# Expert weights in pair-wise pieces of 256 KB, four routing tiles and other step orders in an attention + expert-FFN kernel

### Which function is being tuned?

```python
x = L0_attn_x                                   # (4, 512, 256)
xn = _layernorm(x)
# attention on xn: 16 heads of 16, one k and one v head, rotary on q and k
qkv = xn @ w_attn                               # (256, 288)
q = q * cos + _rotate_half(q) * sin; k = k * cos + _rotate_half(k) * sin
attn = softmax(q @ k.T * hd ** -0.5); att = (attn @ v) @ w_out
# experts on xn: 32 experts of width 96, top 8 of 32, weights normalised
w = softmax(xn @ gate_kernel); w8, chosen = top_k(w, 8); w8 /= w8.sum()
ffn = sum over the chosen e of w8[e] * ((silu(xn @ gate_proj[e]) * (xn @ up_proj[e])) @ down_proj[e])
return x + att + ffn
```

### What was edited?

Chunks are now 8 experts x 16 hidden values, and a piece holds exactly the two chunks of one pair: 36 pieces of 256 KB in place of 24 of 384 KB, in 12 slots of split pieces and 11 of raw ones. Four shuffles with two columns of weights each replace eight. The other rows of the sequence (x_other) and the rotary table (cs) are transferred ahead of all expert pieces. ScalarE converts the projection weights and the token tiles ahead of piece 0. Five warm matmuls each stand behind the two token transposes. The lists of all engines are new. The cut diff has the start of each list; the end of TensorE's list is `("oT", 0), ("PV", 3), ("down", 18), ("out", 0), ("down", 19), ("turn", 1), ("down", 20), ("down", 21), ("oT", 1), ("down", 22), ("down", 23), ("out", 1)`, where before `("out", 1)` stood ahead of `("down", 23)`.

```diff
@@ -30,20 +30,20 @@
 VW = 32
 QH = 4
 QUADS = H // QH
-GE = P // VW
+GE = 8
+ER = P // GE
 NG = E // GE
-GR = GE * M // P
-NCH = NG * GR
-NPAIR = NCH // 2
-PIECE = DC * GR * P
+GP = M // ER // 2
+NPAIR = NG * GP
+PIECE = DC * 2 * P
 GATE, UP, DOWN = range(3)
-PIECES = 3 * NG
-SLOTS = 8
-RAWS = 6
+PIECES = 3 * NPAIR
+SLOTS = 12
+RAWS = 11
 RINGS = 2
 FBANKS = 3
 GBUF, HBUF = 3, 3
-WARM = (18, 10)
+WARM = (18, 10, 5, 5)
 LN_BLOCKS = ((0, 1), (1, 2), (2, 4))
 QPARTS = (slice(0, QH), slice(QH, H))
 FIXED = 8
...
 STEPS = {
-    "sp": [("x", 0), ("x", 1), ("w",), ("load", 0), ("x_other",), ("load", 1), ("cs",), ("load", 2), ("load", 3),
-           ("load", 4), ("load", 5), ("wo",), ("load", 6), ("load", 7), ("load", 8), ("load", 9), ("load", 10),
+    "sp": [("x", 0), ("x", 1), ("w",), ("x_other",), ("cs",), ("load", 0), ("load", 1), ("load", 3), ("load", 4),
+           ("load", 2), ("load", 5), ("load", 6), ("load", 7), ("load", 8), ("load", 9), ("load", 10), ("wo",),
...
-    "pe": [("warm", 0), ("warm", 1), ("xT", 0), ("xT", 1), ("proj", 0), ("proj", 1), ("gate", 0), ("xT_other",),
-           ("up", 0), ("kvo",), ("gate", 1), ("up", 1), ("T1", 0), ("wq",), ("gate", 2), ("kT",), ("up", 2), ("S", 0, 3),
-           ("S", 0, 0), ("gate", 3), ("S", 0, 1), ("down", 0), ("T1", 1), ("down", 1), ("S", 0, 2), ("down", 2),
...
+    "pe": [("warm", 0), ("warm", 1), ("xT", 0), ("warm", 2), ("xT", 1), ("warm", 3), ("proj", 0), ("proj", 1),
+           ("gate", 0), ("up", 0), ("gate", 1), ("xT_other",), ("up", 1), ("kvo",), ("wq",), ("gate", 2), ("T1", 0),
+           ("up", 2), ("gate", 3), ("kT",), ("T1", 1), ("up", 3), ("S", 0, 0), ("S", 0, 2), ("down", 0), ("gate", 4),
...
-    "act": [("hi", 0), ("w_hi",), ("x_hi", 0), ("x_hi", 1), ("hi", 1), ("hi", 2), ("take", "proj", 0), ("take", "proj", 1),
-           ("hi", 3), ("hi", 4), ("x_other",), ("router_exp", 0), ("router_exp", 1), ("tanh", 0), ("q_hi", 0),
-           ("take", "kvo"), ("tanh", 1), ("hi", 6), ("hi", 8), ("take", "wq"), ("take", "T1", 0), ("q_hi", 1),
...
+    "act": [("w_hi",), ("x_hi", 0), ("x_hi", 1), ("hi", 0), ("hi", 1), ("hi", 3), ("take", "proj", 0), ("take", "proj", 1),
+           ("tanh", 0), ("hi", 4), ("router_exp", 0), ("router_exp", 1), ("hi", 6), ("q_hi", 0), ("tanh", 1),
+           ("x_other",), ("hi", 2), ("hi", 8), ("hi", 7), ("hi", 5), ("take", "kvo"), ("hi", 10), ("take", "wq"),
...
-    "dve": [("stats", 0), ("mean", 0), ("stats", 1), ("mean", 1), ("xn", 0), ("xn", 1), ("stats", 2), ("stats", 3),
-           ("x_lo", 0), ("mean", 2), ("x_lo", 1), ("lo", 0), ("lo", 1), ("lo", 2), ("xn_other",), ("logits",), ("lo", 3),
-           ("rope_q_sum", 0), ("lo", 4), ("sg", 0), ("chosen",), ("gu", 0), ("rope_k",), ("weights", 0), ("rope_k_sum",),
...
+    "dve": [("stats", 0), ("mean", 0), ("stats", 1), ("mean", 1), ("xn", 0), ("xn", 1), ("stats", 2), ("x_lo", 0),
+           ("stats", 3), ("x_lo", 1), ("mean", 2), ("lo", 0), ("lo", 1), ("xn_other",), ("lo", 3), ("logits",), ("sg", 0),
+           ("lo", 4), ("rope_q_sum", 0), ("chosen",), ("gu", 0), ("sg", 1), ("weights", 0), ("lo", 6), ("weights", 1),
...
-    "pool": [("rstd", 0), ("rstd", 1), ("w_lo",), ("rstd", 2), ("rope_q", 0), ("rope_q", 1), ("lo", 6), ("h_lo", 0),
-           ("h_lo", 1), ("lo", 5), ("lo", 7), ("lo", 9), ("v",), ("lo", 10), ("lo", 8), ("h_lo", 2), ("hid", 3),
...
+    "pool": [("rstd", 0), ("rstd", 1), ("w_lo",), ("rstd", 2), ("rope_q", 0), ("rope_q", 1), ("lo", 9), ("h_lo", 0), ("v",),
+           ("lo", 5), ("h_lo", 1), ("lo", 13), ("hid", 2), ("lo", 8), ("lo", 15), ("h_lo", 2), ("hid", 3), ("lo", 18),
...
@@ -240,8 +244,8 @@
         def piece(tile, k):
 
             if k % 3 == DOWN:
-                return tile[:, k % SLOTS, :].rearrange("p (r d) -> p r d", r=GR)
-            return tile[:, k % SLOTS, :].rearrange("p (c r j) -> p c r j", c=DC, r=GR)
+                return tile[:, k % SLOTS, :].rearrange("p (r d) -> p r d", r=2)
+            return tile[:, k % SLOTS, :].rearrange("p (c r j) -> p c r j", c=DC, r=2)
 
         def lo_semaphore(k):
 
@@ -277,13 +281,13 @@
         def weigh(eng, on, j, done):
 
             eng.wait_ge(gu_done, j + 1)
-            first, second = 2 * j // GR, (2 * j + 1) // GR
-            eng.wait_ge(shuffle_done, max(SHUFFLE_COUNT[first], SHUFFLE_COUNT[second]))
+            group = j // GP
+            eng.wait_ge(shuffle_done, SHUFFLE_COUNT[group])
             if j >= 2:
 
                 eng.wait_ge(hhi_done, j - 1)
                 eng.wait_ge(*hlo_semaphore(j - 2))
-            weights = wb[:, first:first + 1, :].to_broadcast([P, 2, TOK]) if first == second else wb[:, first:second + 1, :]
+            weights = wb[:, group:group + 1, :].to_broadcast([P, 2, TOK])
             on.tensor_tensor(hid[:, j % 2], gu[:, j % GBUF], weights, ALU.mult).then_inc(done, 1)
 
         def split_hidden(eng, on, j, done):
@@ -380,12 +384,11 @@
                     act.wait_ge(raw_in[k % RAWS], 16 * (k // RAWS + 1))
                     if k >= SLOTS:
 
-                        group, kind = divmod(k - SLOTS, 3)
-                        chunk = GR * group + GR - 1
+                        j, kind = divmod(k - SLOTS, 3)
                         if kind == DOWN:
-                            act.wait_ge(acc_done, acc_count("down", chunk))
+                            act.wait_ge(acc_done, acc_count("down", 2 * j + 1))
                         else:
-                            act.wait_ge((gate_full, up_full)[kind], chunk // 2 + 1)
+                            act.wait_ge((gate_full, up_full)[kind], j + 1)
                     nc.scalar.activation(e_hi[:, k % SLOTS, :], raw[:, k % RAWS, :], ACT.Copy).then_inc(hi_done, 1)
                 elif name == "x_hi":
                     b = at[0]
@@ -520,13 +523,14 @@
                     dve.wait_ge(zero_done, 2)
                     for b in range(OB):
 
-                        nc.vector.tensor_scalar(wgt[:, b, :].rearrange("p (i g) -> p i g", i=GE)[:, :, 0:NG],
-                                                sel[:, b, :].rearrange("p (g i) -> p i g", i=GE), nrec[:, b:b + 1], None, ALU.mult
-                                                ).then_inc(wgt_done, 1)
+                        columns = wgt[:, b, :].rearrange("p (i n) -> p i n", i=GE // 2)[:, :, 0:2 * NG]
+                        nc.vector.tensor_scalar(columns.rearrange("p i (g u) -> p i g u", u=2),
+                                                sel[:, b, :].rearrange("p (g i u) -> p i g u", g=NG, u=2), nrec[:, b:b + 1], None,
+                                                ALU.mult).then_inc(wgt_done, 1)
                 elif name == "shuffle":
                     g = at[0]
                     wait_emptied(dve, ("wq",))
-                    nc.vector.stream_shuffle(wb[:, g, :], wT[:], mask=[g] * VW).then_inc(shuffle_done, 1)
+                    nc.vector.stream_shuffle(wb[:, g, :], wT[:], mask=[2 * g] * ER + [2 * g + 1] * ER).then_inc(shuffle_done, 1)
                 elif name == "rope_q_sum":
                     dve.wait_ge(qprod_done, 3 * (at[0] + 1))
                     heads = QPARTS[at[0]]
@@ -622,12 +626,12 @@
 
             def project(j, kind, full):
 
-                for i in (2 * j, 2 * j + 1):
-                    k = 3 * (i // GR) + kind
-                    w_hi, w_lo = (piece(tile, k)[:, :, i % GR, :] for tile in (e_hi, e_lo))
-                    dst = f_bank(j, kind)[:, i % 2, :]
+                k = 3 * j + kind
+                for i in range(2):
+                    w_hi, w_lo = (piece(tile, k)[:, :, i, :] for tile in (e_hi, e_lo))
+                    dst = f_bank(j, kind)[:, i, :]
                     for part, (weights, half) in enumerate(((w_hi, x_hi), (w_hi, x_lo), (w_lo, x_hi))):
-                        if i % GR == 0 or i % 2 == 0:
+                        if i == 0:
                             if part == 0:
                                 pe.wait_ge(hi_done, HI_COUNT[k])
                             elif part == 2:
@@ -782,12 +786,12 @@
                     project(j, UP, up_full)
                 elif name == "down":
                     i = at[0]
-                    j, k = i // 2, 3 * (i // GR) + DOWN
-                    if i % GR == 0:
+                    j, k = i // 2, 3 * (i // 2) + DOWN
+                    if i % 2 == 0:
                         pe.wait_ge(*lo_semaphore(k))
                     pe.wait_ge(hhi_done, j + 1)
-                    add_to_result(step, h_hi[:, j % HBUF, i % 2, :], h_lo[:, j % HBUF, i % 2, :], piece(e_hi, k)[:, i % GR, :],
-                                  piece(e_lo, k)[:, i % GR, :], hlo_semaphore(j))
+                    add_to_result(step, h_hi[:, j % HBUF, i % 2, :], h_lo[:, j % HBUF, i % 2, :], piece(e_hi, k)[:, i % 2, :],
+                                  piece(e_lo, k)[:, i % 2, :], hlo_semaphore(j))
 
 
 def _tables(first):
@@ -811,9 +815,9 @@
     w_proj = width_on_partitions(np.concatenate([np.asarray(L0_attn_w_attn), np.asarray(L0_ffn_gate_kernel)], 1))
```

(62 more changed lines are left out.)

### What did one profiled run look like?

The page is one execution under the profiler, slowest core; times in us unless marked ns, Lnnn a source line. Parts: engine busy times, 40 slices in busy tenths (PEclk is TensorE's granted clock), DMA queues, the critical chain, the costliest instruction groups (busy, mean ns, idle before and its releaser), DMA issues.

```text
span 104.3 us, 2530 instructions; the slowest of 8 cores (103.6 to 104.3 us)
## 1 busy us (share of the span) xinstructions
PE 93.0 (89%) x742; PEld 84.0 (81%) x742; DVE 75.6 (72%) x135; ACT 61.3 (59%) x97; POOL 45.0 (43%) x45
## 2 busy tenths in 40 slices
PE   0990599976899999999999999999999999999980
PEld 0990599965888998999999959989699999968970
DVE  4532898999979788996995987995028968694521
ACT  5005857474794257976799549533989676715100
POOL 5220819633079969928787970510402620000000
PEclk9999959999999999999999999999999999999999
DMA  1799999950000390093057029800000000000002
GB/s 40 115 308 349 292 274 319 277 147 0 3 0 0 77 364 21 2 297 153 0 189 272 1 26 285 273 25 6 0 3 0 0 0 6 0 0 0 6 0 101
DMA packets 4620, 11.04 MB, mean 106 GB/s; under 512 B 512, under 2 KB 1152, under 8 KB 4608
## 3 DMA queue, kind: packets, MB, share of 16 engines
q1 hardware_dynamic: 4608, 10.88, 33.6%
HBM read 10.62 MB, written 0.26 MB: 104 GB/s over the span
## 4 chain that ended last, share of the span: by engine, by line
PE 74%; DMA 6%; issue 5%; DVE 5%; ACT 3%; POOL 1%; SPq 1%; DVEq 1%; ACTq 0%; POOLq 0%
PE ffn L636 26%; PE acc L611 18%; PE ring L733 8%; PE ring L742 7%; PE ring L752 7%; DMA raw<-experts 6%; PE ring L722 3%; PE ring L685 2%; DVE wgt L523 2%; POOL q_sin L269 1%; PE ring L761 1%; SPq L304 1%; ACT e_hi L389 1%; ACT w_hi L374 1%; DVE sg L584 1%
## 5 line engine op out<-in xcount | busy, mean ns | idle before, releaser
L389 ACT ACTIVATE e_hi<-raw 128x768 fp32r<-128x768 f32 x24 | 19.8, 839 | 7.4 <-DMA raw<-experts 6.5
L560 DVE TENSOR_REDUCE qa<-ring 128x2 fp32r<-128x1024 f32 x16 | 19.5, 1225 | 4.8 <-PE ring L733 4.4
L274 POOL TENSOR_TENSOR e_lo<-raw,e_hi 128x768 fp32r<-128x768 f32 x10 | 18.6, 1874 | 8.7 <-ACT e_hi L389 8.7
L636 PE MATMUL ffn<-x_hi,e_hi 128*128 128x256 f32 x96 | 20.1, 291 | 0.0
L445 ACT ACTIVATE probs<-ring 128x1024 f32<-128x1024 f32 x16 | 16.3, 1023 | 5.7 <-PE ring L742 5.5
L636 PE MATMUL ffn<-x_lo,e_hi 128*128 128x256 f32 x96 | 19.5, 284 | 0.0
L636 PE MATMUL ffn<-x_hi,e_lo 128*128 128x256 f32 x96 | 19.4, 284 | 0.0
L636 PEld LDWEIGHTS ffn<-x_hi,e_hi 128*128 128x128 f32 x96 | 16.2, 194 | 1.6 <-issue 0.2
L274 DVE TENSOR_TENSOR e_lo<-raw,e_hi 128x768 fp32r<-128x768 f32 x14 | 14.8, 1073 | 0.7 <-ACT e_hi L389 0.7
L636 PEld LDWEIGHTS ffn<-x_lo,e_hi 128*128 128x128 f32 x96 | 15.0, 192 | 0.0
L636 PEld LDWEIGHTS ffn<-x_hi,e_lo 128*128 128x128 f32 x96 | 14.9, 191 | 0.0
(11 more groups left out here) (102 smaller groups left out, 140.1 us busy)
## 6 DMA issues: line engine op xcount, KB each, us to landing
raw<-experts SPq DMA_DIRECT2D x24, 384.0 KB, 4.9
w_raw<-w_proj SPq DMA_DIRECT2D x1, 320.0 KB, 5.2
xs<-x SPq DMA_DIRECT2D x2, 128.0 KB, 2.5
xs<-x SPq DMA_DIRECT2D x1, 256.0 KB, 6.6
wo_raw<-w_out SPq DMA_DIRECT2D x1, 256.0 KB, 8.7
out<-xs SPq DMA_DIRECT2D x2, 128.0 KB, 1.8
cs<-cos_sin SPq DMA_DIRECT2D x1, 64.0 KB, 6.9
```

The costliest lines, as they stand in the source:

```text
L274: on.tensor_tensor(e_lo[:, k % SLOTS, :], raw[:, k % RAWS, :], e_hi[:, k % SLOTS, :].bitcast(F32), ALU.subtract).then_inc(done, 1)
L389: nc.scalar.activation(e_hi[:, k % SLOTS, :], raw[:, k % RAWS, :], ACT.Copy).then_inc(hi_done, 1)
L560: nc.vector.tensor_reduce(qa[:, b, head:head + 2, M_AT].bitcast(F32R), scores, AX.X, ALU.max, negate=True).then_inc(ring_by_dve, 1)
L636: mm = pe.matmul(dst, weights[:, c], half[:, c, :], start=part == 0 and c == 0, stop=part == 2 and c == DC - 1)
```

### What were the times without the change?

| what | before |
|---|---|
| time, median of 3 runs | 106.77 us (106.62 to 107.19) |
| the profiled execution: its time / span of its slowest core (2) | 105.94 us / 104.3 us |
| TensorE (PE) busy | 93.0 us, 89% |
| VectorE (DVE) busy | 75.6 us, 72% |
| ScalarE (ACT) busy | 61.3 us, 59% |
| GpSimd (POOL) busy | 45.0 us, 43% |
| conversion of a 128x768 piece on ScalarE, 24 of them | 839 ns each |
| its rest on VectorE (14) / on GpSimd (10) | 1,073 / 1,874 ns each |
| routing shuffle on VectorE, 8 of them | 444 ns each |
| idle TensorE in 5 to 29 us, cores 2 / 0 | 5.0 / 6.1 us |
| the longest waits of TensorE there on core 0 | 1.9 us for x_hi, 1.5 us for xn of the other rows, 1.2 us for wgt |

### What did the forecast say?

TensorE was taken to bound the kernel from about 29 us on. From 106.77 us, 1.4 us for the earlier projection and 1.6 us for the clock dip came off: 103.8 us, 8 chances in 10 for 101.5 to 106.3 us.

### Faster or slower?

Change in run time: +6.9%.

The changed kernel takes 114.29 us, median of 4 runs (113.72 to 114.92), against 106.85 us (106.62 to 107.19) before: ratio 1.069, 95% interval 1.062 to 1.076. The profiled execution took 113.72 us; the span of its slowest core is 112.2 us.

A forecast was written before the change was run, and what follows sets the result against it.

The forecast's parts named there:

- TensorE bounds the kernel from 29 us on: TensorE busy 15.00 of 15.00 us between 35 and 50 us; time only won before 29 us or lost by holes behind.
- The slower side of the forecast, 108 us: Between 35 and 50 us VectorE and GpSimd are busy; late reshuffled weights cost TensorE some 4 us; slower: 0.13.
- The projection would start at about 9.7 us: Start of TensorE's projection, at 11.05 us before; projection weights and token tiles ahead of piece 0 gain 1.4 us.
- The half-speed dip of 13 to 20 us: TensorE's clock at half, then 0.60, loses 3.0 us of work; ten short matmuls filling the idle stretch should remove it.
- The earlier start and half of the dip: Before 29 us: 1.4 us from the earlier projection, 1.6 us from about half of the dip's 3.0 us.
- Four shuffles less: VectorE's routing shuffles, at 444 ns each in the table: about 1.8 us saved, counted as a small term.
- 12 more conversions: ScalarE's added conversions: some 2 us of cost, counted as small because both engines have idle time.

### Why was the prediction wrong?

The prediction was 103.8 us, 3.0 us less than before; the measured time is 114.29 us, 7.4 us more. The main cause of the slowdown is TensorE's clock. On two to eight cores of every execution (10 of 10) the granted clock steps from 1.00 to 0.81, in the two profiled ones at 15.7 to 17 us, and apart from short stretches at half it stays there to the end; the slowest core then needs 112 to 113 us in place of 104 to 105, and it sets the time. In one execution of the changed kernel the span was 111.4 us (median) on the four cores with the step and 103.8 us on the four without, against 103.9 us before: 7.6 us, which is the measured loss of 7.4 us within what cores differ by.

Where the step comes from, as far as the runs show it: in the changed kernel TensorE enters the projections at full clock and works from 5 to 17 us with at most 0.1 us of idle time on seven of the eight cores, while the DMA engines are 70 to 100% busy at 230 to 360 GB/s. With either of the two taken away, none of the 32 cores in four executions had the step, where 10 of 10 executions of the changed kernel had it. With a wait of 1.4 us at about 12 us, made by moving the transposes of the other rows ahead of the first gate projection, the kernel took 108.0 us and no core stepped down; with TensorE unbroken and the transfers held back between 11 and 17 us no core stepped down either (that kernel took 112.5 us, for another reason: its late pieces). The ten warm matmuls behind the transposes are neither enough nor needed: in the kernel before they changed nothing (106.5 us, no step in 10 executions), and without them the changed kernel still stepped down in 7 of 21 executions, 4 of them out of 10 with ten warm matmuls fewer in front as well. With them it did in 10 of 10, and in 7 of 11 with ten fewer in front. So idle time ahead of the projections, 0.4 to 0.8 us at 8 to 11 us with these ten taken out, goes with a rarer step and not with none; and four executions without the step show that it is no longer the rule, but can't tell never from a third. Busy TensorE and dense transfers also don't settle which core steps down: in the profiled execution three of the four cores without the step were as busy as those with it, at the same rate of transfers. The kernel before works without a break too, from about 30 to 95 us, and keeps full clock; its transfers there come in bursts, with a mean of 120 GB/s and less. How long a burst it would take was not tried, nor what the busy VectorE adds, which the added wait quietened as well. That it all acts through the power drawn is not shown either.

The Trainium skill, TensorE: Matmul & The Clock Gate, section "Seeing it yourself", describes a peak-current limit that takes a die to 13/16 of the clock once three of its cores run dense matmuls. The level agrees with the granted 0.81. The rest agrees in part only: in all 24 executions with the step the affected cores were whole pairs (0 and 1, 2 and 3, 4 and 5, 6 and 7), in 13 of them a single pair of the chip, and in the kernel before dense matmuls on all eight cores from 30 to 95 us did not bring it. Here the measurement decides.

Point by point:

- "TensorE bounds the kernel from 29 us on, and its matmuls stay the same", so time could only be won before 29 us or lost by new waits behind: the matmuls are the same in number, but their price was taken for fixed, and a lower clock stood at nothing. This is the step that failed. From 20 us on, TensorE of core 0 waited for 0.8 us in all up to its last matmul, while every pair of matmuls cost 0.27 us in place of 0.24 us. The slower side of the forecast, 108 us, was built on late halves of weights, for which TensorE would wait some 4 us more; TensorE's waits name no such half on any core, so it missed the mechanism and the size.
- The projection would start at about 9.7 us: right, 8.9 to 10.2 us on the eight cores, against 10.0 to 11.1 us before.
- The half-speed dip of 13 to 20 us would go because the ten warm matmuls fill the idle stretch: the dip went, the clock is 1.00 in 8 to 14 us on all cores. But with these ten taken out again it was 1.00 on all cores up to 17 us as well, in the profiled execution, so they were not needed for it. With ten fewer in front of the transposes as well, a dip was back on four cores, earlier: 0.62 to 0.80 between 8 and 11 us and 0.63 to 0.81 between 11 and 14 us. On some cores a short dip to about half came at 20 us instead.
- The earlier start and half of the dip would be paid out as 1.4 + 1.6 = 3.0 us: wrong even where the clock holds. With the ten warm matmuls behind the transposes taken out, seven of the eight executions without the step took 0.998 of the time before (0.995 to 1.001), so the rest of the change brings about nothing. In the changed kernel the first gate projection starts at 11.1 to 12.5 us in place of 12.7 to 14.6 us, but the key tile that attention waits for is begun by VectorE only 0.3 us earlier (medians of eight cores 24.6 and 24.9 us). That fits VectorE's list, which now has two more activation steps, one more product with up, a weighting and a shuffle ahead of that tile (3 x 0.68 + 0.69 + 0.45 = 3.2 us by their rows). VectorE's timeline, core 5 of the changed kernel, then core 0 of the kernel before:

```profile
24.74 0.29 DVE L552 TENSOR_TENSOR ka<-k_rot,ka 128x128 fp32r<-128x128 f32 x1
```

```profile
24.67 0.29 DVE L548 TENSOR_TENSOR ka<-k_rot,ka 128x128 fp32r<-128x128 f32 x1
```

The more advanced projections still gave a lead on some cores, and part of it was lost in new waits between 30 and 60 us: the kernel before has 0.04 us of idle TensorE in that stretch on core 0, the changed one 1.8 us on core 5. TensorE's waits there on core 5 (us in total, times, longest):

```profile
PE ring L737 <- ACT probs L448: 1.0, 2, 0.6
PE ring L737 <- DVE qa L564: 0.7, 1, 0.7
```

Both are score matmuls that wait until ScalarE or VectorE has emptied the ring tile they write to. Of the 1.2 us by which TensorE ends earlier on core 5 than on core 0 of before, 0.9 us is lost behind it: from the first addition of the result to the end of the span it took 103.4 - 99.49 = 3.9 us against 103.7 - 100.65 = 3.05 us.

```profile
99.49 0.76 DVE L604 TENSOR_TENSOR xs<-acc,xs 128x256 f32<-128x256 f32 x2 [1.25 <-PE acc L615]
...
100.00 1.17 SPq L324 DMA_DIRECT2D out<-xs  x2
```

```profile
100.65 0.75 DVE L600 TENSOR_TENSOR xs<-acc,xs 128x256 f32<-128x256 f32 x2 [1.97 <-PE acc L611]
...
101.14 0.82 SPq L320 DMA_DIRECT2D out<-xs  x2
```

The two stores are issued over 1.17 us instead of 0.82 us, and the slower one lands in 2.2 us instead of 1.8 us. What makes them so was not tried.

- Four shuffles less would save VectorE 1.8 us and 12 more conversions cost ScalarE 2 us: right in direction. VectorE's busy time fell from 75.6 to 70.9 us, more than the shuffles account for, and ScalarE's rose from 61.3 to 62.7 us (24 conversions took 19.8 us, 36 take 21.4 us).

### What carries over to other kernels?

Before closing the last idle stretch of TensorE on all eight cores, look at what the DMA engines do at the same time, and read the granted clock of every core in several executions: here an order with a wait of 1.4 us was 6.5 us faster than the one without. When one core's span stands 8 us above its neighbour's with the same work, compare clocks before orders. And a lead won on TensorE in the first 15 us is worth only what the engine that feeds the next shared step can follow; here VectorE began the last step of the keys at about 24.7 us either way.

### What did the runs show of the hardware?

- The granted clock has a level of 0.81 beside 1.00 and 0.50, the others seen here. Once there, a core stayed at it for some 90 us, apart from stretches at half, in both profiled executions of the changed kernel.
- The step takes pairs of neighbouring cores, in 24 of 24 executions with it, one to four pairs at a time; which pair changes from one execution to the next.
- At 0.81 a 128x256 fp32 matmul started every 134 ns in place of 118 ns (0.267 and 0.237 us for two), 13% more, where the clock alone would make 23%. What bounds it at full clock stays open.
- The step is a matter of chance from one execution to the next: it came in 3 of 11, 4 of 10, 7 of 11 and 10 of 10 executions of kernels that differ only in 10 or 20 warm matmuls on zeros. With few runs such a kernel can pass for unchanged.
